# Order and depth of the row requests in the routed part of a mixture-of-experts stage

## What was changed

There are four buffers of `xr` in place of two (`XBUF`), each with a semaphore of its own, and the loops over routed chunks take four chunks a turn, with three behind the last turn. SP starts with the loads of four chunks. Then, for each chunk c, it waits for the last gate product of chunk c, issues the loads of chunk c + 4, and after that waits for the copy of chunk c - 1 and issues its store. The gather buffers `got`, which are used only after the routed phase, now lie in the memory of `xr` (12,288 bytes of a partition, as `got` had).

```diff
--- before.py
+++ after.py
@@ -1462,13 +1462,15 @@
 K_ROUTED = PHASE_A * NSH
 K_LAST = K_ROUTED + 2 * SLOT_CHUNKS
 HRING = 4
+XBUF = 4
 
 
 class Hidden:
 
 
-    def __init__(self, phase, chunk, par, n, k, res):
+    def __init__(self, phase, chunk, par, n, k, res, buf=0):
         self.phase, self.chunk, self.par, self.n, self.k, self.res = phase, chunk, par, n, k, res % HRING
+        self.buf = buf % XBUF
         self.routed = phase == 1
         self.narrow = self.routed and n == 1
 
@@ -1476,12 +1478,12 @@
 
         per = 2 if self.routed else NSH
         n, over = (self.n + d) % per, (self.n + d) // per
-        chunk, phase = self.chunk + over, self.phase
+        chunk, phase, buf = self.chunk + over, self.phase, self.buf + over
         if over and isinstance(chunk, int) and chunk == (PHASE_A, SLOT_CHUNKS, NCHUNK)[phase]:
             if phase == 2:
                 return None
-            phase, chunk = phase + 1, (0, PHASE_A)[phase]
-        return Hidden(phase, chunk, (self.par + over) % 2, n, self.k + d, self.res + d)
+            phase, chunk, buf = phase + 1, (0, PHASE_A)[phase], 0
+        return Hidden(phase, chunk, (self.par + over) % 2, n, self.k + d, self.res + d, buf)
 
 
 def walk_hidden(eng, step):
@@ -1490,9 +1492,9 @@
         for n in range(NSH):
             step(Hidden(phase, chunk, par, n, k + n, par * NSH + n if phase == 0 else 2 + (1 - par) * NSH + n))
 
-    def routed(chunk, par):
+    def routed(chunk, buf):
         for n in range(2):
-            step(Hidden(1, chunk, par, n, K_ROUTED + chunk * 2 + n, par * 2 + n))
+            step(Hidden(1, chunk, buf % 2, n, K_ROUTED + chunk * 2 + n, buf % 2 * 2 + n, buf))
 
     for i in range(2):
         shared(0, i, i, i * NSH)
@@ -1501,10 +1503,11 @@
             shared(0, 2 * g + u, u, (2 * g + u) * NSH)
     for i in range(PHASE_A - 2, PHASE_A):
         shared(0, i, i % 2, i * NSH)
-    with eng.Fori(0, SLOT_CHUNKS // 2) as g:
-        for u in range(2):
-            routed(2 * g + u, u)
-    routed(SLOT_CHUNKS - 1, 0)
+    with eng.Fori(0, SLOT_CHUNKS // XBUF) as g:
+        for u in range(XBUF):
+            routed(XBUF * g + u, u)
+    for c in range(SLOT_CHUNKS // XBUF * XBUF, SLOT_CHUNKS):
+        routed(c, c % XBUF)
     with eng.Fori(0, PHASE_A // 2 - 1) as g:
         for u in range(2):
             shared(2, 2 * g + u + PHASE_A, 1 - u, (2 * g + u) * NSH + K_LAST)
@@ -1531,11 +1534,11 @@
         hg = k.sb("hg", [P, 2, CHUNK])
         hh = k.sb("hh", [P, HRING, CHUNK], F16)
         hl = k.sb("hl", [P, HRING, CHUNK], F16)
-        xr = k.sb("xr", [P, 2, 3, CHUNK], F16)
+        xr = k.sb("xr", [P, XBUF, 3, CHUNK], F16)
         xd = k.sb("xd", [P, XR, C])
         row = k.sb("row", [P, RR, ROW], F16)
         yst = k.sb("y", [P, 2, TC * C])
-        got = k.sb("got", [P, GR, 2, C])
+        got = xr[:].rearrange("p b a n -> p (b a n)").bitcast(F32).rearrange("p (r s c) -> p r s c", r=GR, s=2)
         ps_g = [k.ps(f"gate{i}") for i in range(2)]
         ps_u = [k.ps(f"up{i}") for i in range(2)]
         ps_o = [[k.ps(f"out{u}{b}") for b in range(2)] for u in range(2)]
@@ -1544,7 +1547,7 @@
         s_acc, s_yc = k.sem("shared_added"), k.sem("routed_copied")
         s_xd, s_rhi, s_row = k.sem("row_normalised"), k.sem("row_hi"), k.sem("row_ready")
         s_sc = [k.sem(f"scattered{i}") for i in range(RR)]
-        s_xr = [k.sem(f"slots_turned{i}") for i in range(2)]
+        s_xr = [k.sem(f"slots_turned{i}") for i in range(XBUF)]
         s_ys = [k.sem(f"routed_stored{i}") for i in range(2)]
         s_got = [k.sem(f"gathered{i}") for i in range(GR)]
         s_ca, s_cb, s_out = k.sem("first_added"), k.sem("second_added"), k.sem("stored")
@@ -1581,22 +1584,26 @@
                              yst[:, u].rearrange("p (t c) -> p t c", c=C)).then_inc(s_ys[u], 16)
 
             def reload(c, u):
+
                 sp.wait_ge(s_gate, K_ROUTED + 2 * c + 2)
-                turned(c + 2, u)
+                turned(c + XBUF, u)
 
             for sem in s_sc:
                 sp.wait_ge(sem, 32 * len(range(s_sc.index(sem), T, RR)))
-            turned(0, 0)
-            turned(1, 1)
-            with sp.Fori(0, SLOT_CHUNKS // 2 - 1) as g:
-                for u in range(2):
-                    keep(2 * g + u, u)
-                    reload(2 * g + u, u)
-            c = SLOT_CHUNKS - 3
-            keep(c, 0)
-            reload(c, 0)
-            keep(c + 1, 1)
-            keep(c + 2, 0)
+            for c in range(XBUF):
+                turned(c, c)
+            for c in range(XBUF):
+                reload(c, c)
+                if c > 0:
+                    keep(c - 1, (c - 1) % 2)
+            with sp.Fori(1, SLOT_CHUNKS // XBUF - 1) as g:
+                for u in range(XBUF):
+                    reload(XBUF * g + u, u)
+                    keep(XBUF * g + u - 1, (u - 1) % 2)
+            for c in range(SLOT_CHUNKS // XBUF * XBUF - XBUF, SLOT_CHUNKS + 1):
+                if c + XBUF < SLOT_CHUNKS:
+                    reload(c, c % XBUF)
+                keep(c - 1, (c - 1) % 2)
             for i in range(NCHUNK):
                 sp.wait_ge(s_acc, 2 + i + 1)
                 sp.wait_ge(s_cb, (i + 1) * TC)
@@ -1650,9 +1657,9 @@
                     product(ps_g[b.n % 2][:], off, x).then_inc(s_gate, 1)
                     product(ps_u[b.n % 2][:], off + P, x).then_inc(s_up, 1)
                     return
-                x = xr[:, b.par, 0, :], xr[:, b.par, 2, :], xr[:, b.par, 1, :]
+                x = xr[:, b.buf, 0, :], xr[:, b.buf, 2, :], xr[:, b.buf, 1, :]
                 if b.n == 0:
-                    pe.wait_ge(s_xr[b.par], (b.chunk - b.par) * 24 + 48)
+                    pe.wait_ge(s_xr[b.buf], (b.chunk - b.buf) * (48 // XBUF) + 48)
                     product(ps_g[0][:], coming[0] * (HALF_UP // C), x).then_inc(s_gate, 1)
                     product(ps_u[0][:], coming[0] * (HALF_UP // C) + P, x).then_inc(s_up, 1)
                 else:
```

## The program it belongs to

```python
probs = softmax(x @ router_w)                 # x: 8192 tokens of 192, 8 experts
gates, idx = top_k(probs, 2)
gates = gates / sum(gates)
# dense_g: gates scattered to the 8 experts
g = silu(einsum('bsd,edh->bseh', x, w_gate))  # h = 192
u = einsum('bsd,edh->bseh', x, w_up)
expert_out = einsum('bseh,ehd->bsed', g * u, w_down)
routed = einsum('bse,bsed->bsd', dense_g, expert_out)
shared = silu(x @ ws_gate) * (x @ ws_up) @ ws_down   # hidden 768
alpha = sigmoid(x @ sg_w + sg_b)
out = alpha * shared + (1 - alpha) * routed
```

## Where the time went without the edit

| what | value |
|---|---|
| median of 3 runs | 3632.68 us (3632.09 to 3644.61) |
| the profiled execution's own time | 3634.46 us |
| its span | 3632.7 us |
| mean granted clock of TensorE | 0.801 |
| PE busy | 2486.8 us (68%) |
| DVE busy | 2049.6 us (56%) |
| ACT busy | 1261.2 us (35%) |
| mean DMA rate over the span | 117 GB/s |
| matmul line L1631 idle until DMA moe_xr<-slot_rows | 272.4 us, 37 times |
| SP line L1580 (store) waiting for ACT moe_y L1724 | 375.4 us, 39 times |

### Profiler output for the unedited kernel

The page is one execution under the profiler, slowest core; times in us unless marked ns, Lnnn a source line. Parts: engine busy times, 40 slices in busy tenths (PEclk is TensorE's granted clock), DMA queues, the critical chain, the costliest instruction groups (busy, mean ns, idle before and its releaser), DMA issues. The chain is left out here.

```text
span 3632.7 us, 55266 instructions
## 1 busy us (share of the span) xinstructions
PE 2486.8 (68%) x16492; PEld 1750.2 (48%) x16493; DVE 2049.6 (56%) x5257; ACT 1261.2 (35%) x3021; POOL 1003.0 (28%) x986
## 2 busy tenths in 40 slices
PE   4455555665556266999999998995577644544677
PEld 3444444554445154777777775664333322222344
DVE  7775555665556795666666664658744321111345
ACT  3233333333333333555555553322222221221222
POOL 1265556655555440000000000005156000000454
PEclk9777777777777658999999997775688877777788
DMA  7676667666666024343333446002011222222222
GB/s 237 202 232 215 218 223 234 219 218 217 217 221 220 3 61 88 87 86 83 78 81 92 81 90 198 0 0 77 10 59 62 52 52 60 52 56 57 72 81 73
DMA packets 264281, 423.84 MB, mean 117 GB/s; under 512 B 85384, under 2 KB 185161, under 8 KB 264203
## 3 DMA queue, kind: packets, MB, share of 16 engines
q0 software_dynamic: 58368, 251.71, 21.4%
q1 hardware_dynamic: 205850, 171.37, 18.8%
HBM read 332.22 MB, written 75.44 MB: 112 GB/s over the span
## 5 line engine op out<-in xcount | busy, mean ns | idle before, releaser
L549 DVE SCALAR_TENSOR_TENSOR dfm_samp<-dfm_gath,dfm_wt,dfm_samp 128x192 f32<-128x192 f32 x1728 | 609.3, 414 | 392.1 <-ACT dfm_samp L570 363.0
L511 POOL DMA_INDIRECT dfm_gath<-corner_table,dfm_ix x576 | 585.5, 1016 | 407.8 <-DVE dfm_samp L549 253.8
L646 PE MATMUL dfm_y<-dfm_wconv,dfm_sampT 128*128 128x192 f32 (+1 forms) x1792 | 401.8, 390 | 86.8 <-ACT all_y L590 52.4
L1754 DVE TENSOR_TENSOR moe_hf<-moe_up,moe_hg 128x512 f32<-128x512 f32 x135 | 93.1, 690 | 612.8 <-PE moe_up L1635 425.2
L1177 DVE TENSOR_TENSOR ffn_hf<-ffn_hf,ffn_coef 128x512 f32<-128x512 f32 x387 | 267.3, 691 | 298.6 <-ACT ffn_hf L1141 273.0
L646 PEld LDWEIGHTS dfm_y<-dfm_wconv,dfm_sampT 128*128 128x128 f32 (+1 forms) x1792 | 370.9, 234 | 119.1 <-ACT dfm_sampT L581 62.0
L635 PE MATMUL dfm_t<-all_ident,dfm_samp 128*128 128x128 f32 (+1 forms) x896 | 150.5, 302 | 369.9 <-ACT dfm_sampT L578 234.8
L1118 PE MATMUL ffn_out<-w_dh,ffn_hh 128*128 128x192 f16 x1536 | 378.9, 247 | 7.5 <-DVE ffn_hl L1181 4.3
L1118 PE MATMUL ffn_out<-w_dh,ffn_hl 128*128 128x192 f16 x1536 | 378.4, 246 | 0.0
L1118 PE MATMUL ffn_out<-w_dl,ffn_hh 128*128 128x192 f16 x1536 | 378.4, 246 | 0.0
L1141 ACT ACTIVATE ffn_hf<-ffn_up 128x512 f32<-128x512 f32 x387 | 231.1, 597 | 376.1 <-PE ffn_up L1097 376.1
(11 more groups left out here) (441 smaller groups left out, 5717.8 us busy)
## 6 DMA issues: line engine op xcount, KB each, us to landing
ffn_coef<-comb_by_expert SPq DMA_DIRECT2D x272, 256.0 KB, 5.7
corner_table<-all_y SPq DMA_DIRECT2D x32, 768.0 KB, 6.9
slot_rows<-att_zero_row SPq DMA_DIRECT2D x3, 4992.0 KB, 32.8
slot_out<-moe_y SPq DMA_DIRECT2D x39, 384.0 KB
dfm_gath<-corner_table,dfm_ix POOLq DMA_INDIRECT x576
all_x<-in_x SPq DMA_DIRECT2D x8, 768.0 KB, 8.0
out<-all_x SPq DMA_DIRECT2D x16, 384.0 KB
route_piece<-in_w SPq DMA_DIRECT2D x10, 384.0 KB, 3.3
```

What stands on the lines that cost most here:

```text
L511: nc.gpsimd.indirect_dma_start(out=gath[:, u, n, :], out_offset=None, in_=table, in_offset=bass.IndirectOffsetOnAxis(ap=ix[:, r, n:n + 1], ...
L549: last = nc.vector.scalar_tensor_tensor(out=s, in0=gath[:, u, n, c * C:(c + 1) * C], scalar=wt[:, u, n, c:c + 1], in1=s, op0=ALU.mult, op1 ...
L646: last = nc.tensor.matmul(ps_y[u][:, 0:C], sampT[0:rows(m), u, m * P:(m + 1) * P], wconv[0:rows(m), m, :], start=(m == 0), stop=(m == CONV ...
```

## Expected

The prediction took a store-then-load round trip to bound the routed part: 39 x 4.9 = 191 us plus some ten loop turns and lost clock, about 235 us in place of 536; 3633 - 300 = 3333, forecast 3335 us, range 3295 to 3390.

## Timing with the edit

New time over old: 0.911, so faster.

| | kernel before | kernel changed |
|---|---|---|
| median | 3632.38 us (3620.63 to 3644.61, 10 runs) | 3310.67 us (3294.43 to 3315.06, 9 runs) |
| profiled execution, its span | 3632.7 us | 3299.6 us |
| mean granted clock | 0.801 | 0.821 |
| PE busy | 2486.8 us | 2423.5 us |

The ratio is 0.911, with a 95% interval of 0.9092 to 0.9128. The change takes 322 us off.

What follows compares the result with a forecast made beforehand.

Steps and rivals of the forecast that it cites:

- a round trip: Routed part: loads issued only after the chunk's output store; PE stood idle 7.36 us; the change takes 536 us to about 235.
- two buffers leave no distance to hide the trip: Routed part: besides the late order of requests, two buffers give no room to hide the wait; the change removes both.
- The time of a chunk: Routed part: PE work of 4.9 us a chunk at full clock remains, 39 x 4.9 = 191 us.
- Loop turns: Loop over routed chunks: some ten turns, each estimated at 4 us, with some lost clock behind them.
- SP and the DMA: Routed part: SP needs about 4.6 us per chunk and just keeps up; DMA work, about 3 us, does not bind.
- the milder rival: Routed part: SP or the DMA at 6 to 6.5 us per chunk, giving 3350 to 3370 us; no separate chance given.

## Afterwards

### Why the prediction was right

It gave 3335 us with a range of 3295 to 3390 us; the median is 3310.67 us, 24 us under the point.

**What bound the routed part.** The prediction said: not an engine and not the DMA, but a round trip in which the loads for a buffer leave only after the copy and the store of the chunk, although the buffer had been free since its last gate product. That was right, and it is the main cause of the gain. PE waited 272.4 us for these loads in the kernel before, 37 times for about 7.4 us, and not once in the changed kernel. The routed part went from 542.0 to 219.5 us, 322.5 us less, of which 255 us are PE's idle time and 67 us its busy time, since the granted clock there rose from 0.74 to 1.00.

**Which part does it.** The prediction said that two buffers leave no distance to hide the trip, and named both parts as if both were needed. That was wrong. With two buffers and the early request alone the kernel took 3305.04 us, a ratio of 0.9121; with four buffers and the old order alone 3290.52 us, a ratio of 0.9075; the whole change has 0.911. Either alone brings the whole gain, within the noise of these runs. From the last gate product of a chunk to the first of the chunk after the next PE has 4.9 + 0.65 us of work, and the loads need 3.7 us of issue and some 1.6 us more, so even two buffers just hide them: PE waited for a load once, for 1.6 us. With four buffers a request that leaves after the copy still has two chunks in hand. The place of the store, which the description of the change speaks of, is worth little: with the loads issued ahead of the store after the same waits as in the kernel before, the kernel took 3606.5 us beside 3622.01 us, 15.5 us less.

**The time of a chunk.** The prediction took 4.9 us from a stretch in which both buffers were full. The work is exactly that: 4.90 us a chunk in the kernel in which PE reads no expert number. But the changed kernel takes 5.51 us. The missing term is the register load by which PE learns the expert of a chunk, with the short register instructions behind it, ahead of the next chunk's first gate product. Only eight short products, about 0.65 us, are queued ahead of it, and PE stands idle for 0.3 to 0.8 us. In the kernel before it went unseen, since PE had to wait 7.4 us for the rows in any case. Without these register loads the kernel took 3279.76 us, a ratio of 0.9047 against 0.911, and its routed part was 23 us shorter in the trace.

**The early request makes that load slow.** Half of the idle time is made by the change itself. Its request leaves SP when the last gate product ends, and just then PE reads its register: that load took 0.58 to 0.93 us, once in each chunk, where it takes 0.30 us otherwise. With the request put off to the next chunk's up product the kernel took 3274.23 us beside 3286.39 us for the changed kernel on the same chip, and a chunk 5.21 in place of 5.54 us. With four buffers and the old order a chunk takes 5.21 us too. How the request holds up the register load isn't settled: what was shown is that it goes with the moment of the request, not with the number of loads or stores in flight; and a few register loads at the ends of the phase don't follow even that rule, as the last section tells. The Trainium skill, page "DMA: Bandwidth & Descriptors", section "Latency and other measured facts", puts the floor of a `tensor_load` at about 600 ns. The trace doesn't bear this out as a floor: the loads here take 302 ns in the median where no request is in their way, and only the disturbed ones are near the page's figure or above it.

**Loop turns.** The prediction added 40 us for ten turns of the loop over routed chunks, from gaps at one place in the shared part. That term was mis-sized by a factor of ten. Without register loads the chunks follow each other every 4.89 us from the second on, turns included. With register loads that no request disturbs, three chunks take 5.1 us each and the fourth, with the turn in it, 5.5 us, so a turn costs 0.4 us and the nine turns some 3.5 us. In the changed kernel the register load starts later by as much at a turn: 0.02 us ahead of SP's request where it mostly starts 0.39 us ahead. It was luck that the term covered the register loads, which the prediction had left out. It put 235 - 191 = 44 us on top of the chunks' 4.9 us; measured were 38 x (5.51 - 4.90) = 23 us. The 21 us between them are most of the 24 us by which the point was too high.

**SP and the DMA.** SP needs 3.73 + 0.42 us of issue in 5.5 us and waits for PE; in the kernel without register loads it keeps up with 4.9 us a chunk. The DMA share is 0.50. Neither binds, as predicted, and the milder rival, SP or the DMA at 6 to 6.5 us a chunk, did not come about.

### What to carry to other kernels

When an engine waits for a buffer's load, look for the moment at which the buffer was free and for the moment at which the load was requested; if a wait for something else stands between them, either an earlier request or more buffers (here two more) can hide it, and the two do not add up. A stretch in which all buffers were full, at the start of the stage, tells the pace that is left to win, but it must be one that holds the small latencies too: a register load that was hidden in a long wait comes into sight once that wait is gone. Read a value that PE needs for the next chunk behind long products, not behind short ones: moving the load was not tried, but the second register load of each chunk, which stands among long products, left no wait in the changed kernel. And try the moment of a request before adding more buffers.

### What the runs showed of the hardware

A register load of PE from SBUF took 302 ns in the median, and 577 to 932 ns when it began between 0.4 us before and 0.1 us after SP began to issue the first of three transposing loads (27 of 54 in both traces of the changed kernel, in 2870 to 3020 us, and 27 of 54, at 564 to 622 ns, with the early request and two buffers; none over 500 ns of 57 and of 58 in the kernels that ask at another moment). Register loads that fell into the issue of the later ones of the three, such as that at 2951.7 us in the changed kernel, were not slowed down. This moment is not the whole condition. Outside that stretch, in the changed kernel, three register loads that began 0.18 to 0.32 us before a first transposing load (at 2844.6, 2854.8 and 2860.4 us) took 300 to 318 ns, one at 2851.5 us, beside the second of three, took 610 ns, and one at 3033.3 us, 1.6 us after SP had issued its last transposing load, took 600 ns.

The transposing loads and stores slowed no product down: in the kernel without register loads, with a DMA rate of 143 GB/s and a DMA share of 0.54 from 2840 to 3060 us, a chunk takes 4.90 us, as the one chunk did in the kernel before for which both buffers were full and no load was under way.
